# Two gated cross-attention and mixture-of-experts layers on one core: routing rows stored once, four score banks in the last batches, packed constants, reordered setup and energies

**Profiler page.** One profiled execution on the slowest core, in us unless ns is written; L12 is line 12 of the kernel. 1 busy time (PEld: TensorE's weight loads), 2 busy tenths in 40 slices (PEclk: granted clock), 3 DMA queues, 4 the chain that ended last, 5 costly groups with the idle time before them and its releaser, 6 DMA issues.

```text
span 1064.7 us, 24592 instructions
## 1 busy us (share of the span) xinstructions
PE 923.6 (87%) x9812; PEld 636.5 (60%) x9812; DVE 750.2 (70%) x1420; ACT 571.0 (54%) x1214; POOL 310.4 (29%) x276
## 2 busy tenths in 40 slices
PE   4469899999999987699997679999999998842996
PEld 3126566666666664588885246666656666532885
DVE  6677677777776718579997966887887782042996
ACT  1315456656566665256663135667666666521664
POOL 2600302112112100157773502143224221002764
PEclk9559899999999998599998658999999997665999
DMA  6670404034032110466550620441343131016652
GB/s 151 115 162 2 110 5 114 30 86 114 29 86 60 28 32 2 128 172 171 166 153 21 158 64 17 98 114 44 72 113 92 24 85 31 2 17 134 166 161 54
DMA packets 49007, 90.01 MB, mean 85 GB/s; under 512 B 21816, under 2 KB 32252, under 8 KB 48892
## 3 DMA queue, kind: packets, MB, share of 16 engines
q1 hardware_dynamic: 48892, 88.44, 34.8%
HBM read 47.32 MB, written 1.75 MB: 46 GB/s over the span
## 4 chain that ended last, share of the span: by engine, by line
PE 63%; DVE 14%; POOL 6%; ACT 6%; DMA 5%; issue 4%; SPq 1%; POOLq 0%; DVEq 0%; ACTq 0%
PE ps L1167 20%; PE po L1188 16%; PE pm L1137 9%; POOL tmpf L771 6%; PE pc L1102 5%; PE ps L1171 4%; PE pc L1115 4%; DVE vaug L533 3%; DVE qsel L524 3%; ACT qsel L941 3%; DMA routing<-vaug 2%; DVE mx_part L420 2%; DVE junk L423 2%; ACT probs L847 1%; DMA wts<-in_experts 1%
## 5 line engine op out<-in xcount | busy, mean ns | idle before, releaser
L847 ACT ACTIVATE probs<-ps 121x400 f32<-121x400 f32 (+1 forms) x768 | 347.7, 502 | 162.1 <-PE ps L1171 92.0
L1167 PE MATMUL ps<-qst,kst 128*121 128x400 f32 (+3 forms) x768 | 301.3, 457 | 15.7 <-ACT probs L847 14.2
L420 DVE TENSOR_REDUCE mx_part<-pm 100x2 f32<-100x964 f32 x192 | 213.6, 1158 | 58.3 <-PE pm L1137 57.6
L1167 PEld LDWEIGHTS ps<-qst,kst 128*121 128x121 f32 (+3 forms) x768 | 140.0, 193 | 108.5 <-ACT probs L847 71.0
L1274 PE MATMUL pm<-qsel,qst 128*128 128x400 f32 x660 | 159.3, 366 | 40.3 <-DVE qsel L524 36.5
L423 DVE CUSTOM_DVE_ANT_0 junk<-pm,negq 100x964 bf16<-100x964 f32 x128 | 143.6, 1159 | 61.8 <-PE pm L1137 61.7
L1188 PE MATMUL po<-probs,vaug 121*32 121x100 f32 x6144 | 182.3, 262 | 1.3 <-ACT probs L847 1.3
L1188 PEld LDWEIGHTS po<-probs,vaug 121*32 121x32 f32 x6144 | 137.7, 114 | 52.6 <-issue 50.1
L1137 PE MATMUL pm<-khi,qbd 32*100 32x482 f32 x768 | 133.9, 488 | 35.8 <-DVE mx_part L420 12.7
L1274 PEld LDWEIGHTS pm<-qsel,qst 128*128 128x128 f32 x660 | 123.5, 197 | 58.8 <-DVE qsel L524 57.7
L771 POOL TENSOR_TENSOR tmpf<-vaug,wb 128x400 f32<-128x400 f32 x55 | 68.5, 1245 | 227.7 <-DMA wb<-routing 166.0
(11 more groups left out here) (179 smaller groups left out, 897.9 us busy)
## 6 DMA issues: line engine op xcount, KB each, us to landing
kst<-khi SPq DMA_DIRECT2D x128, 180.5 KB, 4.0
wb<-routing SPq DMA_DIRECT2D x66, 200.0 KB, 3.8
ctxT<-in_ctxT SPq DMA_DIRECT2D x16, 722.0 KB, 4.3
kst<-klo SPq DMA_DIRECT2D x64, 180.5 KB, 3.9
wts<-in_experts SPq DMA_DIRECT2D x55, 192.0 KB, 3.7
wb<-routing SPq DMA_DIRECT2D x22, 400.0 KB, 4.1
qsel<-qhi SPq DMA_DIRECT2D x16, 100.0 KB, 2.4
kst<-kst SPq DMA_DIRECT2D x7, 180.5 KB, 3.5
```

What stands on the lines that cost most here:

```text
L420: ins = nc.vector.tensor_reduce(parts[:, 2 * i:2 * i + 2, j, x], bank, AX, ALU.max)
L847: nc.scalar.activation(probs[t % 2][0:r, g * GQ:(g + 1) * GQ], ps[0:r, n % 2, 0:GQ], ACT.Exp, scale=SCALE).then_inc(s["probs_ready"], 1)
L1167: mm = nc.tensor.matmul(ps[0:r, n % 2, 0:GQ], kst[b % 2][0:rows, g, t * KEY_TILE:t * KEY_TILE + r], qst[b % 2][0:rows, g * GQ:(g + 1) * GQ ...
```

**Old kernel.**

| | before |
|---|---|
| median of 3 runs | 1056.97 us (1054.69 to 1059.21) |
| profiled execution's own time | 1066.47 us |
| span of the profiled execution | 1064.7 us |
| TensorE busy | 923.6 us (87%) |
| VectorE (DVE) busy | 750.2 us (70%) |
| ScalarE (ACT) busy | 571.0 us (54%) |
| GpSimd (POOL) busy | 310.4 us (29%) |
| mean granted TensorE clock | 0.886 of full |

**Task.**

```python
x: (8, 100, 128); ctx: (8, 1444, 128); energies: (8, 1444, 8); mask: (100, 1444)
for l in (0, 1):
    q, k, v = ln(x) @ Wq, ctx @ Wk, ctx @ Wv          # 16 heads of width 8
    p = softmax(where(mask, q @ k.T / sqrt(8), min))   # layer 0; layer 1 also
    x = x + tanh(g_xattn[l]) * ((p @ v) @ Wo + bo)     #   weighs v by energy gates
    # experts: layer 0 has 64 of width 64 (8 chosen of grouped ones, capacity 128)
    # and a shared one of width 128; layer 1 has 8 of width 352 (2 chosen)
    h = silu(t @ w_gate.T) * (t @ w_up.T)              # t = ln(x), for every expert
    x = x + tanh(g_ffn[l]) * sum_e(route[t, e] * (h_e @ w_down_e))
```

**Modification.**

- Routing rows of layer 1 are stored once (8 rows) instead of 22 times each; a unit's spread reads one or two of these rows over 128 partitions.
- In the last batch of each layer the scores go to four PSUM banks (two of them from the row-maxima tile `pm`), and TensorE issues all four groups of a tile before the value product of the tile before.
- The 26 constants are packed by the host into two arrays, one transfer each.
- The transposed mask is fetched by ScalarE's queue, the first value projection and its copies stand ahead of the mask rows and of tanh, and TensorE runs 16 products of zeros at the start.
- The low part of the queries is taken behind quad 0; the row of maxima of batch 0 is transferred ahead of the second key stack.
- The bias and gate work and the steps of the energy gates are divided between batches 0 to 6.

```diff
@@ -60,9 +60,20 @@
 E1, I1 = 8, 352
 UNITS1 = E1 * I1 // 128
 
-STRETCHES = [128 // F0, 16]
-SPREADS = [2, 1]
 RING = 4
+
+
+def spans_of(l, u):
+
+    if l == 0:
+        return [(2 * u + i, F0 * i, F0 * i + F0) for i in range(2)]
+    cuts = sorted({128 * u, 128 * u + 128} | {e * I1 for e in range(E1) if 128 * u < e * I1 < 128 * u + 128})
+    return [(lo // I1, lo - 128 * u, hi - 128 * u) for lo, hi in zip(cuts, cuts[1:])]
+
+
+def spread_by(l, u):
+
+    return 16 * sum(len(spans_of(l, v)) for v in range(u % RING, u + 1, RING))
...
@@ -96,6 +107,9 @@
 MASK_ROWS = 31
 
+WARM = 16
+
+
 PARTS = {"a": (0, 6), "b": (6, 8)}
 
 TURN_SLOT, LOGITS_SLOT = 4, 6
...
@@ -111,9 +125,14 @@
 
-CONSTS_EARLY = ["wk0", "bk0", "wv0", "ident", "wq0", "bq0", "head4_mask", "first"]
-CONSTS_LATE = ["head_mask", "bv0", "gates", "wo0", "bo0", "before", "tie_mask", "wr0", "ebias",
-               "wk1", "bk1", "wv1", "wq1", "bq1", "bv1", "wo1", "bo1", "wr1"]
+CONSTS_EARLY = [("wk0", 128, 128), ("bk0", 128, 1), ("wv0", 128, 128), ("ident", 128, 128), ("wq0", 128, 128),
+                ("bq0", 128, 1), ("head4_mask", 128, J), ("first", 128, S)]
+CONSTS_LATE = [("head_mask", 128, J), ("bv0", 128, 128), ("gates", 128, 4), ("wo0", 128, 128), ("bo0", 128, 128),
+               ("before", S, S), ("tie_mask", S, 64), ("wr0", 128, E0), ("ebias", S, E0),
+               ("wk1", 128, 128), ("bk1", 128, 1), ("wv1", 128, 128), ("wq1", 128, 128), ("bq1", 128, 1),
+               ("bv1", 128, 128), ("wo1", 128, 128), ("bo1", 128, 128), ("wr1", 128, E1)]
+EARLY_COLS = sum(cols for _, _, cols in CONSTS_EARLY)
+LATE_COLS = sum(cols for _, _, cols in CONSTS_LATE)
 PE_STEPS = ["xnT0_0", "xnT0_1", "any_b", "q0_0", "q0_1",
             "xnT1a_0", "xnT1a_1", "logits0a", "xnT1b", "logits0b", "ranks", "wT0", "moe_sum0", "y0_0", "y0_1", "xnT2_0", "xnT2_1", "q1_0", "q1_1",
             "xnT3a_0", "xnT3a_1", "logits1a", "xnT3b", "logits1b", "wT1", "moe_sum1", "y1_0", "y1_1"]
...
@@ -135,30 +154,32 @@
             return ctx.enter_context(nc.semaphore(name))
 
-        ident = sb("ident", [128, 128])
+        early = sb("early", [128, EARLY_COLS])
+        late = sb("late", [128, LATE_COLS])
+        const = {}
+        for pack, names in ((early, CONSTS_EARLY), (late, CONSTS_LATE)):
+            at = 0
+            for name, rows, cols in names:
+                const[name] = pack[0:rows, at:at + cols]
+                at += cols
...
@@ -256,6 +277,12 @@
         pc = ctx.enter_context(nc.psum_tensor("pc", [128, 512], F32))
 
+        def score_bank(b, n):
+
+            if b < B - 1:
+                return ps[:, n % 2, :]
+            return (ps[:, 0, :], ps[:, 1, :], pm[:, 2, :], pm[:, 3, :])[n % J]
+
         first_k_bank = [pc[:], pm[:, 2, :], pm[:, 3, :]]
         first_v_bank = [pm[:, 0, :], pm[:, 1, :], po[:]]
...
@@ -352,13 +380,14 @@
             def mask_rows():
 
-                dve.wait_ge(mask_in, 48)
+                dve.wait_ge(mask_in, 16)
                 step(nc.vector.tensor_reduce(any_q[:], mask_u[:], AX, ALU.max))
                 several([nc.vector.tensor_scalar(any_two[:, 0:1], any_q[:], BIG, None, ALU.mult),
                          nc.vector.tensor_scalar(any_two[:, 1:2], any_q[:], -BIG, None, ALU.mult),
                          nc.vector.tensor_scalar(any_diag[:], ident[0:S, 0:S], any_q[:, 0:1], None, ALU.mult)], "any_diag")
+                first_k_low(0)
                 dve.wait_ge(pe_done, PE_MARK["any_b"])
-                step(nc.vector.tensor_copy(any_b[:], pc[:, 0:S]), "any_b")
+                step(nc.vector.tensor_copy(any_b[:], po[:, 0:S]), "any_b")
 
             def mask_fill():
...
@@ -375,24 +404,35 @@
                                                         ps[:, v, 0:HALF].rearrange("p (b q) -> p b q", q=S),
                                                         bq[l][:, 0:1], keep, ALU.add, ALU.mult))
                     step(nc.vector.tensor_copy(qhi[:, cols], q_f32[v]), f"qhi{l}")
+                if l == 0:
+                    mask_fill()
+
+            def queries_low(l):
+
                 several((nc.vector.tensor_tensor(qlo[:, v * HALF:(v + 1) * HALF], q_f32[v],
                                                  qhi[:, v * HALF:(v + 1) * HALF], ALU.subtract) for v in range(2)),
                         f"q_ready{l}")
 
-            def energy_gates():
+            en = tmpf[0:KEY_TILE, 0:B * KEY_TILES * 8].rearrange("p (t e) -> p t e", e=8)
+
+            def energy_sums():
 
                 dve.wait_ge(energy_in, 32 * B)
-                en = tmpf[0:KEY_TILE, 0:B * KEY_TILES * 8].rearrange("p (t e) -> p t e", e=8)
                 step(nc.vector.scalar_tensor_tensor(en, en, -1.0, en, ALU.mult, ALU.max))
+
+            def energy_scaled():
+
                 step(nc.vector.tensor_reduce(egate[:], en, AX, ALU.add))
                 step(nc.vector.tensor_scalar(egate[:], egate[:], 10.0 / 8.0, -1.0, ALU.mult, ALU.add), "energy")
+            def energy_gates():
+
                 dve.wait_ge(act_done, ACT_MARK["energy_exp"])
                 step(nc.vector.tensor_scalar(egate[:], egate[:], 1.0, None, ALU.add))
                 step(nc.vector.reciprocal(egate[:], egate[:]), "gate_ready")
 
             several([nc.vector.memset(ones_b[:], 1.0), nc.vector.memset(ones_f[:], 1.0), nc.vector.memset(zero_b[:], 0.0),
-                     nc.vector.memset(rowmax[:], 0.0), nc.vector.memset(mx_part[:], 0.0)])
+                     nc.vector.memset(rowmax[:], 0.0), nc.vector.memset(mx_part[:], 0.0)], "constants")
             dve.wait_ge(x_in, 16)
             layer_norm(0)
...
@@ -477,22 +517,35 @@
                             quad_max(b + 2, t - ROW_SLOT)
 
-                dve.wait_ge(act_done, ACT_MARK["tanh"])
-                step(nc.vector.tensor_scalar(wo[l][:], wo[l][:], tgates[:, l:l + 1], None, ALU.mult))
-                step(nc.vector.scalar_tensor_tensor(xres[:], bo[l][0:S, :].unsqueeze(1).broadcast_to([S, B, D]),
-                                                    tgates[0:S, l:l + 1], xres[:], ALU.mult, ALU.add))
                 for k in range(QUADS):
                     quad_max(0, k)
+                    if k == 0:
+                        queries_low(l)
                     if k in FIRST_K_TAKEN:
                         k_low(1, FIRST_K_TAKEN.index(k))
                 row_max(0)
                 for k in range(QUADS_AHEAD):
                     quad_max(1, k)
                 slots(0)
+                dve.wait_ge(act_done, ACT_MARK["tanh"])
+                step(nc.vector.tensor_scalar(wo[l][:], wo[l][:], tgates[:, l:l + 1], None, ALU.mult))
+                slots(1)
+                step(nc.vector.scalar_tensor_tensor(xres[:], bo[l][0:S, :].unsqueeze(1).broadcast_to([S, B, D]),
+                                                    tgates[0:S, l:l + 1], xres[:], ALU.mult, ALU.add))
+                slots(2)
+                if l == 0:
+                    energy_sums()
+                slots(3)
+                if l == 0:
+                    energy_scaled()
+                slots(4)
+                if l == 0:
+                    dve.wait_ge(consts_late, 16)
+                    step(nc.vector.tensor_copy(before_b[:], before[:]))
+                slots(5)
                 if l == 0:
                     energy_gates()
-                for b in range(1, B - 1):
-                    slots(b)
+                slots(6)
 
                 layer_norm(2 * l + 1, "a")
                 normalise(B - 2)
...
@@ -632,14 +685,10 @@
                 best_of(r3(ex), r3(sl), 2, 0, B)
                 step(nc.vector.tensor_tensor(rw[:, 0:B * E1], ex, sl, ALU.mult), "weights1")
 
-            dve.wait_ge(consts_early, len(CONSTS_EARLY) * 16)
+            dve.wait_ge(consts_early, 16)
             dve.wait_ge(pool_init, 2)
-            first_k_low(0)
             mask_rows()
             queries(0)
-            mask_fill()
-            dve.wait_ge(consts_late, len(CONSTS_LATE) * 16)
-            step(nc.vector.tensor_copy(before_b[:], before[:]))
             attention(0)
             layer_norm(1, "b")
             split_tokens(0, "b")
...
@@ -762,7 +811,7 @@
 
                 def weigh(u, slot):
 
-                    pool.wait_ge(m["wb_in"][slot], landed(u, slot, RING, 16 * SPREADS[l]))
+                    pool.wait_ge(m["wb_in"][slot], spread_by(l, u))
                     for v in range(2):
                         pool.wait_ge(m["prod_done"], u * 2 + (v + 1))
                         if not (isinstance(u, int) and u == 0):
...
@@ -844,7 +893,7 @@
 
                     if b * KEY_TILES + t >= 2:
                         act.wait_ge(s["pv_done"], b * KEY_TILES + (t - 1))
-                    nc.scalar.activation(probs[t % 2][0:r, g * GQ:(g + 1) * GQ], ps[0:r, n % 2, 0:GQ], ACT.Exp,
+                    nc.scalar.activation(probs[t % 2][0:r, g * GQ:(g + 1) * GQ], score_bank(b, n)[0:r, 0:GQ], ACT.Exp,
                                          scale=SCALE).then_inc(s["probs_ready"], 1)
 
                 def k_high(b, c):
```

(109 more changed lines are left out.)

38 lines of the change are left out of this document (17 added, 21 removed).

**Effect.** Faster: a run takes 3.8% less time than it did.

| | before | after |
|---|---|---|
| median | 1057.05 us (4 runs, 1054.69 to 1059.21) | 1016.95 us (4 runs, 1012.92 to 1018.28) |
| ratio after / before | | 0.9615, 95% interval 0.9581 to 0.9649 |
| span of the profiled execution | 1064.7 us | 1015.3 us |
| TensorE busy | 923.6 us (87%) | 918.7 us (90%) |
| VectorE busy | 750.2 us (70%) | 751.9 us (74%) |

The change took 40.1 us, 3.8%, off the time.

The account below looks back on a forecast made before the run. The prediction took a different wait in each place, all on the chain that sets the end, as the bound. Savings of 22 + 12 + 2 + 3 + 8 + 8 = 55 us off 1056.97 gave 1003 us, range 988 to 1019.

Parts of the forecast that it names:

- The store of layer 1's routing rows: Second routing write, waited for 24.06 us: rows written once should cost about the first layer's 2.27 us, 22 us less.
- The way to a slower kernel: Spreads reading one DRAM row for up to 128 partitions as slow as the old write: 1064 us; chance of slower 0.02.
- The start: Start of the kernel: value copies first let row-max quads start about 9 us earlier; with packed constants, 12 us less.
- The 3 us for packed constants: Start of the kernel: one packed constant transfer instead of eight adds an estimated 3 us to the saving.
- The start of layer 1: Start of layer 1: an estimated gain of 2 us.
- The energies' steps: After batch 0, energy reduction (2.05 us) and two smaller steps hold VectorE while TensorE waits; spread between batches, about 3 us less.
- the residual update: At the start: taken out of the way, it repays the query remainder moved in behind quad 0.
- Part of it can be lost: Caveat on the 55 us sum: moved VectorE work that stalls quads can lose part of it; no size given.
- The last batches: Last batch of each layer: four score banks cut a key tile from 2.89 to about 2.2 us, 8 us less per layer.

**Why the prediction was right, and where its sum was not.**

The forecast was 1003 us in a range of 988 to 1019, from savings of 55 us; 40 us were saved (1016.95 us, ratio 0.9615, 0.9581 to 0.9649). Direction and range held, but the point was 14 us too low, and the result lies only 2 us inside the upper end of the range. The main cause of the gain is the routing store: with it alone changed the kernel took 1034.04 us against 1056.96, 22.9 of the 40.1 us.

- **The store of layer 1's routing rows was to save 22 us.** It saved 22.9; the wait fell from 24.06 to 1.64 us. The way to a slower kernel, that reading one row for up to 128 partitions is slow, did not occur: a unit of the experts took 3.67 us, before 3.64. The prediction counted 22 repeats of each row in the old store; there were 44 (1100 KB). Its term rests on the wait and not on that count.
- **The start was to save 12 us.** It did: the first scores moved from 76.5 to 64.4 us. The reasons were only half seen. The prediction named the value copies behind tanh. VectorE itself also waited for tanh ahead of its first maximum, 8.09 us in the kernel before; with its bias work left there and all else reordered it waited 11.04 us, and the start gained 4.4 us instead of 12. The 3 us for packed constants came from no row; the mask addend was ready 4.0 us earlier, but neither the packing nor the mask's move to ScalarE's queue was tried alone. And the early row of maxima, not credited at all, is needed to keep it: transferred behind the second key stack as before, it cost 4.1 us (1021.06 us).
- **The start of layer 1 was to save 2 us**, an estimate from no row. The stage before it got 3.0 us shorter in the profile, but with the store alone changed it was already 2.1 us shorter, so the term is not shown.
- **The energies' steps, "spread between batches, about 3 us less", gave about that.** Without them behind batch 0 that interval of layer 0 got 6.4 us shorter, more than said, and batches 2 to 6, where they now stand, got 3.3 us longer: 3.1 us net by the profile.
- **The step that failed is the residual update.** The prediction took it "out of the way" of the start and put its cost at the new place, between batches 1 and 2, at nothing; that "Part of it can be lost" to such stalls it said without a size. There the update (2.4 us) held TensorE. In layer 0 the interval got 3.2 us longer, and in layer 1 it took 45.1 us instead of 36.5, because behind a pause of 1.5 us the granted clock stood at 0.53 for 18 us. With layer 1's update alone put back the kernel took 1008.2 us, 8.8 us less. With all the moved VectorE work put back it took the same as the changed kernel, 1017.35 us, so that the moves gained nothing in total. Cut in slices of one batch in the middle of batches, the same work let the kernel take 1004.03 us. That this is near the forecast is in part luck: the energies' steps then cost next to nothing (7.1 us less behind batch 0, and not 3), which makes up for last batches that gave less than said.
- **The last batches were to save 8 us each.** With four banks alone the kernel took 10.1 us less, 3.8 in layer 0 and 5.4 in layer 1 by the profile. The tiles gained about what was said or more (in layer 1 from 2.62 to 1.75 us at full clock). In layer 0 the routing on VectorE ended last and held the tail: with the logits one key tile earlier the stage got 2.9 us shorter and the median 2.7 us. The 8 us for layer 1 were taken over from layer 0 and not read from a row. There the stage got 16.3 us shorter in the profiles, but 8.7 of them are due to the profiled run of before, which had the clock at 0.59 in that batch and which the timed runs behind the median, to judge by their times, do not resemble. Why the 12 tiles' 10 us came out as 5.4 to 7.6 there was not followed further.

Errors of about 12 us in the residual update (3.2 + 8.6) and 6 in the last batches (16 said, 10.1 measured), less 2 where other terms came out better, make about the 15 us between 55 and 40. Stages of single profiles and differences of medians are added here, so it can't come out closer.

**What to carry to other kernels.**

Work of an engine that is not the bottleneck is free only where that engine has slack in the same short interval. Here it was free in slices inside the loop and not between loops, where other engines' boundary work stands too, unless the bottleneck engine waited there for something else anyway. So price a moved step at its new place, and not only at its old one. Before crediting a shortened last stage, look for what each engine must do in program order ahead of its end. And compare the profiled run's time with the timed ones before a term is read off a stage of it; here one stage held 9 us of low clock that the runs behind the median seem not to have had.

**What was not expected of the hardware.**

- A short pause of TensorE can cost several times its length: busy 6.52 of 8 us, then 18 us at a granted clock of 0.53 under full load. It need not: the same update with TensorE busy 7.78 of 9 us in layer 0, and with 9.23 of 10 us at another boundary, left the clock at 1.00.
- The same VectorE instruction took 0.28 or 1.39 us, and another 1.28 or 2.38, depending on whether a GpSimd instruction had begun just before it.
- A store whose outer dimension was 8 kept the DMA engines at 4 to 5 tenths busy while it was waited for, 24.06 us for 1100 KB.
- The run-to-run spread follows the clock: eleven runs of the kernel before lay between 1051.86 us (mean granted clock 0.899) and 1064.75 us (0.882).
